# RWKV mixing, two-token attention and eight experts: one straight program for each engine over all chunks, chunk 0 first, experts on one chunk of 256 columns, and the two best experts by top-eight and match-and-replace

**Trace summary.** How to read it: one execution, slowest core, us unless ns; L and a number is a source line. 1 busy time by engine, 2 the same in 40 slices (tenths; PEclk the granted TensorE clock), 3 DMA queues, 4 the chain that set the end, 5 groups by cost and what they waited for, 6 DMA issues and landing times.

```text
span 176.6 us, 3892 instructions
## 1 busy us (share of the span) xinstructions
PE 154.2 (87%) x1165; PEld 145.8 (83%) x1165; DVE 138.6 (78%) x619; ACT 78.3 (44%) x174; POOL 52.0 (29%) x85
## 2 busy tenths in 40 slices
PE   0668768399899989998999899989999999999970
PEld 0537555289799989998999899989999999999960
DVE  2778789897887699779977997799898679667452
ACT  2215725415843645264526452655275433433410
POOL 5432742908601152115221522142233003100101
PEclk9999965859999999999999999999999999999996
DMA  3898000000000000100010001000100100100101
GB/s 86 231 298 233 2 0 0 0 0 4 4 0 4 2 0 4 32 0 0 0 30 0 0 0 30 0 0 0 30 0 0 33 0 2 32 1 0 30 4 30
DMA packets 8348, 4.94 MB, mean 28 GB/s; under 512 B 1544, under 2 KB 7824, under 8 KB 8336
## 3 DMA queue, kind: packets, MB, share of 16 engines
q1 hardware_dynamic: 8272, 4.79, 9.7%
q0 software_dynamic: 64, 0.00, 0.0%
HBM read 3.74 MB, written 1.05 MB: 27 GB/s over the span
## 4 chain that ended last, share of the span: by engine, by line
PE 59%; DVE 18%; issue 11%; POOL 3%; DMA 3%; SPq 2%; ACT 2%; DVEq 1%; POOLq 0%; ACTq 0%
PE D L590 25%; PE Q L554 8%; PE Z L571 6%; PE Z L572 6%; PE Z L573 6%; DVE res L753 3%; DMA x_rows<-in_L_attn_x 3%; PE Q L549 2%; DVE csum L765 1%; DVE stats L699 1%; DVE e_val L853 1%; DVE kv L966 1%; PE Q L523 1%; PE Q L684 1%; POOL rstd L370 1%
## 5 line engine op out<-in xcount | busy, mean ns | idle before, releaser
L590 PE MATMUL D<-w_sb,hid 128*128 128x128 f32 x512 | 68.5, 277 | 1.9 <-DVE res L753 1.8
L590 PEld LDWEIGHTS D<-w_sb,hid 128*128 128x128 f32 x512 | 62.5, 191 | 3.3 <-issue 3.0
L402 ACT ACTIVATE hid<-Z 128x512 f32<-128x512 f32 x64 | 38.1, 596 | 51.8 <-PE Z L573 51.7
L753 DVE SCALAR_TENSOR_TENSOR res<-D,gates,res 128x128 f32<-128x128 f32 (+1 forms) x128 | 39.9, 345 | 14.1 <-PE D L590 11.9
L571 PE MATMUL Z<-x_hi,w_hi 128*128 128x256 f32 (+1 forms) x128 | 41.9, 327 | 0.0
L573 PE MATMUL Z<-x_hi,w_lo 128*128 128x256 f32 (+1 forms) x128 | 36.4, 284 | 0.0
L572 PE MATMUL Z<-x_lo,w_hi 128*128 128x256 f32 (+1 forms) x128 | 36.3, 284 | 0.0
L321 POOL TENSOR_TENSOR rstd<-var_eps,neg_half 128x2 f32<-128x2 f32 x16 | 12.3, 766 | 71.7 <-DVE var_eps L710 71.5
L571 PEld LDWEIGHTS Z<-x_hi,w_hi 128*128 128x128 f32 x128 | 24.6, 192 | 0.1
L572 PEld LDWEIGHTS Z<-x_lo,w_hi 128*128 128x128 f32 x128 | 24.6, 192 | 0.0
L573 PEld LDWEIGHTS Z<-x_hi,w_lo 128*128 128x128 f32 x128 | 24.4, 190 | 0.0
(11 more groups left out here) (109 smaller groups left out, 228.1 us busy)
## 6 DMA issues: line engine op xcount, KB each, us to landing
w_sb<-in_L_ffn_w SPq DMA_DIRECT2D x1, 1024.0 KB, 6.5
out<-res SPq DMA_DIRECT2D x8, 128.0 KB, 1.8
x_rows<-in_L_attn_x SPq DMA_DIRECT2D x2, 448.0 KB, 4.0
att_w<-in_L_ffn_in_proj_w SPq DMA_DIRECT2D x1, 192.0 KB
x_rows<-in_L_attn_x SPq DMA_DIRECT2D x1, 128.0 KB, 2.1
mix_w<-in_L_attn_Wk SPq DMA_DIRECT2D x1, 64.0 KB, 2.1
mix_w<-in_L_attn_Wv SPq DMA_DIRECT2D x1, 64.0 KB, 2.2
mix_w<-in_L_attn_Wr SPq DMA_DIRECT2D x1, 64.0 KB, 2.2
```

Source lines behind the costliest of these rows:

```text
L402: nc.scalar.activation(hid[:, e % HG].rearrange("p t n -> p (t n)"), Z[e % 2][:, :], ACT.Gelu).then_inc(hid_set[e], 1)
L590: last = nc.tensor.matmul(D[e % 2][:, b * P:(b + 1) * P], hid[:, e % HG, t, b * P:(b + 1) * P], w2_sb[:, e, t, :], start=(t == 0), stop=(t ...
L753: last = dve.scalar_tensor_tensor(out=rows, in0=D[e % 2][:, b * P:(b + 1) * P], scalar=gates[:, b, e:e + 1], in1=rows, op0=ALU.mult, op1=A ...
```

**Starting point.**

- time, median of 3 (lowest to highest): 178.44 us (178.43 to 178.78)
- the profiled execution: span from first to last instruction: 176.6 us
- busy: PE / DVE / ACT / POOL: 154.2 / 138.6 / 78.3 / 52.0 us
- mean granted TensorE clock: 0.953
- share of the ending chain: PE / DVE / issue / POOL / DMA: 59 / 18 / 11 / 3 / 3 %

**Reference program.**

```python
# layer 1: mixing along time
xn = layernorm(x, gamma, beta)
k, v, r = xn @ Wk.T, xn @ Wv.T, xn @ Wr.T
td, tf = sigmoid(time_decay), sigmoid(time_first)
kv = k * v
csum = cumsum(kv * td ** t, axis=1)              # over the 1024 tokens
wkv = tf * kv + td * shifted_by_one(csum)
x = layernorm(x + (sigmoid(r) * wkv) @ Wo.T)
# layer 2: attention over an axis of length 2 (the batch, causal), 16 heads of 8, then experts
hn = layernorm(x, ln1_w, ln1_b)
q, k, v = split(hn @ in_proj_w.T + in_proj_b)
x1 = x + attention(q, k, v) @ out_proj_w.T + out_proj_b
hn2 = layernorm(x1, ln2_w, ln2_b)
rp = softmax(hn2 @ router_w.T)                   # 8 experts
gates = the two largest of rp, zero elsewhere
hmid = gelu(einsum('th,ehf->tef', hn2, w1))      # all 8 experts, F = 256
y = einsum('tef,efh->th', hmid * gates, w2)
out = layernorm(x + x1 + y)
```

**Change tried.** Every engine's program is now one written-out list of steps over all chunks, with no turns and no loop, and its order is new. Each step's tiles have two buffers where there was one (the mixing and attention tiles), or one for each chunk (the router's). The steps of chunk 0 come first on every engine; the first norm is done for one chunk at a time, and the input comes in four groups of transfers, the last behind w2. The experts stay at 256 columns, in units k = 8 * chunk + expert; the two halves of an expert's hidden layer have a PSUM bank each, with a GELU of 256 columns each. The router copies the logits to SBUF on ScalarE, takes the eight largest sorted (`max`), puts the first two in a list and marks them with `match_replace`; the eleven steps of the old selection, with ranks for ties, go. The carry copy of the scan goes, and the negated mean moves to GpSimd. The matmuls, their shapes and number, are the same.

```diff
...
-    LEADS = 4
-    LN0_GROUPS = {-4: (0, 1), -3: (1, 3), -2: (3, 5), -1: (5, NC)}
...
+    UNITS = tuple((c, c + 1) for c in range(NC))
...
-        def turns(eng, interval):
-
-            for i in range(-LEADS, 1):
-                interval(i)
-            with eng.Fori(1, NC - LEADS + 1) as i:
-                interval(i)
-            for i in range(NC - LEADS + 1, NC + 1):
-                interval(i)
...
-            for b in range(B):
-                sp.dma_start(x_rows[:, 1:NC, b], x_view[:, 1:NC, b]).then_inc(ld_x[1], 16)
+            load_x(1, 1, 2)
...
+            load_x(2, 2, 4)
             sp.dma_start(w2_sb[:, :, :, :], w2.rearrange("e (t p) h -> p e t h", p=P)).then_inc(ld_w2, 16)
...
+            load_x(3, 4, NC)
...
+            def negate_mean(c):
+                pool.wait_ge(ln_moments[1], c + 1)
+                wait(pool, shift_set, c + 1 - R)
+                pool.tensor_scalar(neg_mean[:, c % R], moments[:, 1, c % R, :, 0], -1.0, None, ALU.mult).then_inc(neg_mean_set, 1)
...
-            def gelu(c, e):
-                wait(act, z_made[e], c + 1)
-                if e >= HG:
-                    wait(act, down_done[e - HG], c + 1)
-                else:
-                    wait(act, down_done[E - HG + e], c)
-                nc.scalar.activation(hid[:, e % HG].rearrange("p t n -> p (t n)"), Z[e % 2][:, :],
-                                     ACT.Gelu).then_inc(hid_set[e], 1)
...
+            def logits_copy(c):
+                act.wait_ge(logits_made, c + 1)
+                nc.scalar.copy(lg[:, c].rearrange("p b e -> p (b e)"), AT[:, 0:B * E]).then_inc(logits_set, 1)
...
+            def gelu(k, t):
+                width = tokens(k)[2]
+                act.wait_ge(z_made, FT * k + t + 1)
+                wait(act, down_done, k - HG + 1)
+                nc.scalar.activation(hid[:, k % HG, t, 0:width], Z[t][:, 0:width], ACT.Gelu).then_inc(hid_set, 1)
...
+            def up(k, t):
+                e = k % E
+                first, end, width = tokens(k)
                 if e == 0:
+                    pe.wait_ge(x_lo_set, end)
+                if k < E and e % 2 == 0:
                     pe.wait_ge(w1_lo_set, e // 2 + 1)
+                if k == 0:
+                    pe.wait_ge(value_out_set if t == 0 else att_b_set, 1)
+                wait(pe, hid_set, FT * (k - 1) + t + 1)
+                z = Z[t][:, 0:width]
+                hi = x_hi[:, first:end, :].rearrange("p c n -> p (c n)")
+                lo = x_lo[:, first:end, :].rearrange("p c n -> p (c n)")
+                f = slice(t * P, (t + 1) * P)
+                nc.tensor.matmul(z, w1_hi[:, e, f], hi, start=True, stop=False)
+                nc.tensor.matmul(z, w1_hi[:, e, f], lo, start=False, stop=False)
+                nc.tensor.matmul(z, w1_lo[:, e, f], hi, start=False, stop=True).then_inc(z_made, 1)
...
+            def down(k):
+                e = k % E
+                width = tokens(k)[2]
+                if k == 0:
                     pe.wait_ge(ld_w2, 16)
+                    pe.wait_ge(rout_wT_set, 1)
+                pe.wait_ge(hid_set, FT * (k + 1))
+                wait(pe, y_set, k - 1)
+                for b in range(width // P):
                     for t in range(FT):
+                        last = nc.tensor.matmul(D[k % 2][:, b * P:(b + 1) * P], hid[:, k % HG, t, b * P:(b + 1) * P],
                                                 w2_sb[:, e, t, :], start=(t == 0), stop=(t == FT - 1))
+                last.then_inc(down_done, 1)
...
+            turn_mix_weights(); turn_xn(0); make_kr(0); make_v(0); turn_att_weights(); turn_rout_weights()
+            fold_value_out(); fold_att_bias(); make_mix(0); turn_xn(1); make_kr(1); make_v(1); turn_hn(0)
+            make_kq(0); make_vo(0); make_mix(1); make_score(0); make_att(0); turn_xn(2); make_kr(2); make_v(2)
+            turn_hn(1); turn_hn2(0); make_kq(1); make_logits(0); turn_xn(3); make_vo(1); up(0, 0); up(0, 1)
+            make_score(1); up(1, 0); up(1, 1); down(0); make_att(1); up(2, 0); up(2, 1); down(1); up(3, 0); up(3, 1)
+            make_mix(2); up(4, 0); up(4, 1); make_v(3); turn_hn2(1); up(5, 0); up(5, 1); down(2); up(6, 0); up(6, 1)
+            down(3); up(7, 0); up(7, 1); down(4); up(8, 0); up(8, 1); turn_hn(2); down(5); make_logits(1); down(6)
+            up(9, 0); make_kq(2); up(9, 1); make_vo(2); up(10, 0); make_score(2); up(10, 1); make_kr(3); make_att(2)
...
-                route(route_eq2, soft_den, route_cand2, soft_rec, route_best2, soft_exp, route_sel2, soft_sum,
-                      route_sel)
...
+            def scan(c):
+                if c == 0:
+                    dve.wait_ge(csum_begun, 1)
+                dve.wait_ge(wkv_in_set, c + 1)
+                wait(dve, csum_set, c)
+                for b in range(B):
+                    last = dve.tensor_tensor_scan(csum[:, b, c * TB + 1:(c + 1) * TB + 1], ones[:, 0:TB],
+                                                  wkv_in[:, c % R, b, :], csum[:, b, c * TB:c * TB + 1], ALU.mult, ALU.add)
                 last.then_inc(csum_set, 1)
+            def route_top(c):
+                dve.wait_ge(logits_set, c + 1)
+                for b in range(B):
+                    last = dve.max(top[:, c, b, :], lg[:, c, b, :])
+                last.then_inc(top_set, 1)
+            def route_less(u):
+                first, end = UNITS[u]
+                dve.wait_ge(top_set, end)
+                dve.tensor_tensor(of_unit(lm, u), of_unit(lg, u), of_unit(top, u)[:, :, 0:1].to_broadcast([P, (end - first) * B, E]),
+                                  ALU.subtract).then_inc(lm_set, 1)
+            def route_best(u):
+                if u == 0:
+                    dve.wait_ge(best_cleared, 1)
+                dve.wait_ge(top_set, UNITS[u][1])
+                dve.tensor_copy(of_unit(best, u)[:, :, 0:2], of_unit(top, u)[:, :, 0:2]).then_inc(best_set, 1)
+            def route_mark(u):
+                first, end = UNITS[u]
+                dve.wait_ge(best_set, u + 1)
+                for c in range(first, end):
+                    for b in range(B):
+                        last = dve.match_replace(marked[:, c, b, :], best[:, c, b, :], lg[:, c, b, :], FAR)
+                last.then_inc(marked_set, 1)
+            def soft_kept(u):
+                dve.wait_ge(marked_set, u + 1)
+                dve.wait_ge(e_set, u + 1)
+                dve.scalar_tensor_tensor(out=of_unit(e_sel, u), in0=of_unit(marked, u), scalar=FAR, in1=of_unit(e_val, u),
+                                         op0=ALU.is_equal, op1=ALU.mult).then_inc(e_sel_set, 1)
...
+            def add(k):
+                e = k % E
+                first, end, width = tokens(k)
+                dve.wait_ge(down_done, k + 1)
+                if e == 0:
+                    dve.wait_ge(res_set, end)
+                    dve.wait_ge(gates_set, k // E + 1)
                 else:
+                    dve.wait_ge(y_set, k)
+                for n in range(width // P):
+                    c, b = first + n // B, n % B
+                    last = dve.scalar_tensor_tensor(out=res[:, c, b, :], in0=D[k % 2][:, n * P:(n + 1) * P],
+                                                    scalar=gates[:, c, b, e:e + 1], in1=res[:, c, b, :],
+                                                    op0=ALU.mult, op1=ALU.add)
+                last.then_inc(y_set, 1)
...
+            first_constants(); stats0(0); moments0(0); variance0(0); sigmoid_negate(); xn_rows(0); sigmoid_end()
+            stats0(1); decay_begin(); decay_double(1); decay_double(2); decay_double(3); decay_double(4)
+            decay_double(5); kv_product(0); moments0(1); variance0(1); scan(0); wkv_sum(0); mix_gated(0); xn_rows(1)
+            u_sum(0); stats1(0); moments1(0); variance1(0); att_bias_rows(); kv_product(1); stats0(2); stats0(3)
+            scan(1); wkv_sum(1); moments0(2); hd_cols(0); mix_gated(1); variance0(2); moments0(3); variance0(3)
+            qk_product(0); u_sum(1); stats1(1); moments1(1); pv_product(0); variance1(1); xn_rows(2); x1_begin(0)
+            x1_end(0); stats2(0); moments2(0); variance2(0); stats0(4); xn_rows(3); hn2_rows(0); stats0(5)
+            hd_cols(1); kv_product(2); moments0(4); variance0(4); low_x(0); route_top(0); route_less(0)
+            qk_product(1); route_best(0); route_mark(0); scan(2); pv_product(1); wkv_sum(2); mix_gated(2)
+            x1_begin(1); x1_end(1); stats2(1); moments2(1); variance2(1); soft_den(0); soft_rec(0); soft_exp(0)
+            soft_sum(0); soft_kept(0); hn2_rows(1); soft_inverse(0); gates_of(0); add(0); u_sum(2); add(1)
...
+            stats1(7); moments1(7); variance1(7); low_x(6); add(43); add(44); out_rows(3); moments3(4); add(45)
+            variance3(4); route_top(6); route_less(6); hd_cols(7); add(46); route_best(6); route_mark(6); add(47)
+            qk_product(7); soft_den(6); soft_rec(6); soft_exp(6); soft_sum(6); soft_kept(6); pv_product(7)
...
```

(170 more changed lines are left out.)

1103 lines of the change are left out of this document (410 added, 693 removed).

**Outcome.** Faster: a run takes 3.1% less time than it did.

| | before | changed |
|---|---|---|
| time, median | 178.60 us (178.43 to 178.78) | 173.26 us (171.67 to 173.82) |
| ratio | | 0.9685, 95% interval 0.9633 to 0.9738 |
| span of the profiled execution | 176.6 us | 172.0 us |
| busy PE / DVE / ACT / POOL | 154.2 / 138.6 / 78.3 / 52.0 us | 151.2 / 134.1 / 89.4 / 54.6 us |
| first expert matmul starts | 38.8 us | 37.1 us |

The changed kernel is faster by 3.1%, within the predicted range. Its spread, 2.2 us, goes along with the mean granted clock: 0.960 for the 171.67 us execution and 0.927 for the two near 173.8.

A forecast was written before the change was run, and what follows sets the result against it. TensorE was taken to bound the middle, leaving the lead-in to win: span 176.6 - 6.5 + 1.0 = 171.1 us, plus 1.8 us outside it, gives 172.9 us, between 168.5 and 178.5.

The forecast's parts named there:

- Shorter router work on VectorE lies off the path: In the middle, TensorE busy 19.55 of 20 us was taken as the bound; shortening VectorE's router work (17.46 busy) would gain nothing.
- 1.0 us more after the first expert matmul, for new waits and the mixing of chunk 2: After the experts start: TensorE owes some 0.5 us more for mixing chunk 2, plus 0.5 us for waits in the written order.
- The first expert matmul at 32.3 us, 6.5 us earlier: Lead-in: with chunk 0 first, VectorE has about 22 us of steps ahead of the low part instead of about 26.
- The strongest way to the other side: Fixed order makes TensorE wait in seven expert stretches, 1.2 us each, 8.4 us in all, giving 180.3 us; slower had chance 0.16.

**Why the prediction was right in its time and wrong in its terms.**

The prediction forecast 172.9 us and the kernel takes 173.26 (ratio 0.9685, interval 0.9633 to 0.9738). The direction and the size came out, but the size by luck: two errors nearly cancel. The first expert matmul started 4.8 us later than forecast (37.1 us for 32.3), and the span from there was 3.9 us shorter than forecast (134.9 us for 138.8).

**The main cause of the measured gain.** The router's selection on VectorE is shorter, which closes TensorE's gaps between experts, and the new order lets the experts start sooner. The first is the larger part. Of the span 4.6 us went: 2.9 us after the first expert matmul (137.8 to 134.9 us), and 1.7 us before it (38.8 to 37.1 us). The new selection put alone into the old order, with the loop written out, has 134.7 us after the first expert matmul, as little as the changed kernel; it took 175.63 us beside 178.14 (ratio 0.985, 0.981 to 0.990). So behind that start the new order adds nothing that the shorter selection does not bring. The new order with the old selection has the first expert matmul at 37.3 us, so the earlier start is the order's; but TensorE then waits 5.1 us in all for VectorE, and the kernel took 179.73 us (1.009, 1.006 to 1.012). Both together took 172.3 to 173.3 us (0.965 and 0.969 in two comparisons). So the new order is a loss of 1.6 us with the old selection and a gain of about 3 us with the new one (0.985 to 0.969 or 0.965). The 2.9 us are more than the 2.3 us of idle TensorE that went between 45 and 120 us. In the kernel with the new selection alone a turn of the loop takes 16.95 us between the same two transposes and before 17.54, 0.59 less where the trace shows 0.45 of idle; that is most of the rest, and why a wait costs more than its idle time is open.

**"Shorter router work on VectorE lies off the path": wrong.** It rested on TensorE being busy 19.55 of 20 us and VectorE only 17.46. But the 0.45 us of idle came back in each of the four turns of the loop, and it was a wait on VectorE: the down matmul waited for an expert's add (1.8 us in 4 waits), and the add stood behind the selection. One more wait, 0.5 us for the second norm's rows, stood in the turn ahead of them. VectorE's 2.5 us of slack in 20 did not help, because its program has a fixed order and the steps that TensorE needs stand behind the router's. It was not that one add either: when it was put ahead of the selection, TensorE waited 0.6 us in each of the four turns for the second norm's rows instead, and the kernel took 180.29 us beside 178.14. The four turns are a loop before and written out in the kernel with the new selection alone, and the loop was not tried by itself; but the wait in the turn that is written out in both fell too, from 0.48 to 0.26 us, and with the old selection in the new order TensorE waited again, without any loop.

**"1.0 us more after the first expert matmul, for new waits and the mixing of chunk 2": wrong in sign.** From the first expert matmul to the end the span fell from 137.8 to 134.9 us, 2.9 us less where 1.0 more was forecast. No wait of TensorE is left between 45 and 160 us.

**"The first expert matmul at 32.3 us, 6.5 us earlier": wrong, 37.1 us, 1.7 us earlier.** The term was counted in VectorE's steps alone, about 22 us of them ahead of the low part of the input instead of about 26. That count was near: VectorE is busy for 23.4 us ahead of it instead of 26.4. But in the lead-in the chain of waits also runs through TensorE, and there TensorE was idle half of the time (busy 5.00 of 10 us from 20 to 30 us) and its granted clock was 0.63, that is at 1.2 GHz for most of the time instead of 2.4: an up matmul took 0.41 us at that clock and 0.28 at full clock. The prediction had this clock before it (0.67 in the same stretch of the kernel before) and left it out of the sum. With 57 unused transposes in TensorE's idle time of the lead-in the clock was 1.00, the first expert matmul started at 32.8 us and the kernel took 168.00 us, against 172.27 for the changed kernel on the same chip. VectorE's work ahead of the low part is 23.3 us there, the same, and ends 3.3 us earlier. That is the start that the prediction forecast, within 0.5 us; so the half clock, and not the count of VectorE's steps, kept it from coming. The Trainium skill, "TensorE: Matmul & The Clock Gate", section "What's actually happening", says that "the default state is throttled, and activity releases the throttle". These two kernels agree: from 20 to 30 us the granted clock is 0.62 without the transposes and 1.00 with them.

**VectorE's steps stretched beside GpSimd** were a rival for the same loss, and they do not account for it. In the kernel with the unused transposes they are as long as in the changed one (two scans 2.27 us in both, the norm rows of chunk 0 1.85 and 1.84 us), and its experts start at 32.8 us. The stretch itself is real. In two traces of the changed kernel the low part of the input took 1.42 us when it started 0.13 us behind a subtraction of GpSimd, and 0.41 us when it started 0.02 us ahead of it; the subtraction then took 1.52 us instead of 1.27. The first expert matmul came 0.24 us earlier in the second. The Trainium skill, "SBUF — State Buffer", section "SBUF: two separate sides", says that of a VectorE instruction with two SBUF inputs and a GpSimd instruction that reads SBUF, whichever starts first holds a shared pair of ports for its whole duration, and the other is blocked; these two traces agree. In a kernel without these subtractions the first expert matmul came only 0.3 us earlier in the traced execution, with TensorE at half clock from 20 to 40 us; other executions of it were 4 us shorter, and of them there is no trace. What the stretching costs when the clock is full is open.

**The strongest way to the other side** in the prediction, that the fixed order makes TensorE wait in each expert stretch, did not happen with the new router. It did with the old one: six waits of 0.54 to 1.06 us for the key-query product, 5.1 us in all, and 179.73 us.

**What to carry to other kernels.**

An engine that sets the time and is 97% busy, with the same small idle time in each turn, is waiting for another: look up who ends it and what stands ahead of that step in the other engine's program. Shortening that chain counts even on an engine with slack, and a reordering and a shorter step are to be priced together, since here one was a loss without the other. In a lead-in made of short waits, read the granted clock and price TensorE's steps in the chain at that clock; idle time filled with unused matmuls gave more here (4.3 us) than the whole rest of the lead-in's reordering (1.7 us).

**What was unexpected of the hardware.**

Filling TensorE's idle time also took the spread away: 0.24 us between the slowest and the fastest execution, against 1.3 us for the changed kernel beside it and 2.2 us in the first comparison. In the changed kernel the faster executions had the higher mean clock (0.969 and 0.960, against 0.927 for the slowest). That does not hold everywhere: the new order with the old selection took 180.03 us at a mean clock of 0.993 and 178.57 at 0.958, and the kernel without GpSimd's subtractions 173.35 us at 0.997 and 169.21 at 0.963. No trace shows why.

The top eight of two groups of eight took 0.22 us together, and each match-and-replace of 8 elements appears as two instructions, a load of 0.09 us and a replacement of 0.15 us:

```profile
36.53 0.22 DVE L819 MAX8 top<-lg 128x8 f32<-128x8 f32 x2
...
37.28 0.09 DVE L839 MATCH_VALUE_LOAD marked<-best,lg 128x8 f32 x1
37.36 0.15 DVE L839 MATCH_REPLACE8 marked<-best,lg 128x8 f32<-128x8 f32 x1
```
